# A 2D spectral filter on one core: the inverse transform along H split into even and odd frequencies

## The chip, the cores and the metric

One core of a Trainium2 chip runs the whole kernel. The metric is the device time of one execution in microseconds. The engines are TensorE (PE, with its weight loads as PEld), VectorE (DVE), ScalarE (ACT), GpSimd (POOL) and SyncE (SP), which issues the transfers.

## What is computed

The input is `x`, 2 images of 128 x 128 positions with 768 channels in 8 blocks of 96, all float32. Four spectral layers follow each other. Each transforms along H and W, mixes the channels of a block at every frequency with a two-layer network, shrinks softly, transforms back and adds its input:

```python
xf  = rfft2(x, axes=(1, 2))                         # layers 0 to 2
o1r = relu(ein(xr, w1[0]) - ein(xi, w1[1]) + b1[0]); o1i = relu(ein(xi, w1[0]) + ein(xr, w1[1]) + b1[1])
o2r = ein(o1r, w2[0]) - ein(o1i, w2[1]) + b2[0];     o2i = ein(o1i, w2[0]) + ein(o1r, w2[1]) + b2[1]
x   = irfft2(softshrink(o2r) + 1j * softshrink(o2i), s=(H, W)) + x
# layer 3: the same with one real network on f.real - f.imag (a Hartley transform)
```

The kernel transforms once, stays in the frequency domain for all four layers, and transforms back once.

## The kernel before, in words

A *unit* is one image and one block of 96 channels; there are 16. The loop runs over the 8 blocks, and its body holds the two images. For each unit the stages are:

- **A and B**, the forward transforms along W (L468) and H (L483 to L486): products of 128x128 and 128x64 blocks with constant matrices.
- **The layers** (L492 to L613): products of 64x64 quadrants (three layers) and of 96 columns (the Hartley layer), with the shrinking on VectorE (L767, L769), ReLU on ScalarE (L727) and biases on GpSimd. One step in each layer handles the two edge columns (`add_edges`, L776 to L795).
- **T**, the turn: TensorE transposes the spectrum `S` (L667), ScalarE and VectorE copy it out of PSUM into `ZT` (`take_turn`), so that the 128 frequencies of H lie on the partitions.
- **C**, the inverse along H (L678): for every channel one product of `ZT[:, c, :]` (128 frequencies of H x 128 rows of W) as weights with `idft_h` (128 x 128). Four channels fill one PSUM bank of 512 columns, 24 banks a unit, in four banks in turn (6, 7, 3, 4). ScalarE takes the even ones, VectorE the odd ones (`take_c`), into `V[w, h, c]`, which lies over `S`. TensorE waits for the copy of the bank four before (`c_taken`), and for the copies of T that read the banks used first (`t_taken`).
- **D**, the inverse along W (L690, L692), 17 chunks of four rows of H, with ScalarE's copies of odd parts, VectorE's sums and differences (L862 to L865) and the stores. It begins when all of C's copies are done.

What sets the order: each engine has one program, in the order in which it is written, and engines wait for each other by counting semaphores. There is no scheduler. A product in float32 stands in the trace as two records of a weight load and a matmul.

Of the kernel before, what the change touches and what calls it, by code (L numbers as in the profile page):

```python
# [8 lines left out]
ALU = mybir.AluOpType  # L9
ACT = mybir.ActivationFunctionType  # L10

P = 128
H = W = 128
KW = W // 2 + 1
HALF = H // 2
NSUM = HALF + 1
CB = 96
# [12 lines left out]

CONST_SHAPES = [("dft_w", P), ("dft_h", P), ("idft_h", P), ("idft_w_sum", P), ("idft_w_diff", P), ("identity", P),
                ("edge_a", CB), ("edge_lower", CB), ("edge_upper", CB), ("sign", W_COLS), ("hartley_sign", 3 * CB),
# [18 lines left out]
N_B = 3 * N_G  # L51
N_C = CB // 4
POS = np.array([0, HALF] + list(range(1, HALF)))
# [53 lines left out]
T_EDGE = T_TILES.index((EDGES, 0))  # L107
T_BANKS = (0, 1, 2, 7, 3, 4, 5)
N_TT = len(T_TILES)
# [35 lines left out]
def constants():  # L145
    def cos(a):
        return np.cos(2 * np.pi * (a % 128) / 128)

    def sin(a):
        return np.sin(2 * np.pi * (a % 128) / 128)  # L150
    n = np.arange(128)
    k65, k63 = np.arange(65), np.arange(1, 64)
    m = {}
    m["dft_w"] = np.hstack([cos(np.outer(n, POS)), -sin(np.outer(n, POS[2:]))])

    c_h = cos(np.outer(k65, n))
    c_h[[0, 64]] *= 0.5
    s_h = sin(np.outer(k63, n))
    m["dft_h"] = np.vstack([c_h, s_h])
    m["idft_h"] = np.hstack([cos(np.outer(n, k65)), sin(np.outer(n, k63))])  # L160

# [34 lines left out]
def spectral_layers(nc, x, w, par, hw, hpar, consts, out, n_img, n_blk):  # L196
    n_unit = n_img * n_blk
    with ExitStack() as ctx:
        def sb(name, shape):
            return ctx.enter_context(nc.sbuf_tensor(name, shape, F32))  # L200

        def sem(name):
            return ctx.enter_context(nc.semaphore(name))

        const = sb("const", [P, CONST_COLS])
        mat, at = {}, 0
# [9 lines left out]
        V = St[:, 0:P * CB].rearrange("p (h c) -> p h c", c=CB)  # L216
# [4 lines left out]
        ZT = Tt[:, 4 * CB:4 * CB + CB * P].rearrange("p (c s) -> p c s", s=P)  # L221
# [8 lines left out]
        odd = [odd_t[:, 4 * i * CB:4 * (i + 1) * CB].rearrange("p (h c) -> p h c", c=CB) for i in range(2)]  # L230
        E = sb("E", [P, 3, P])
        mark = sb("mark", [1, N_STEP])

# [8 lines left out]
        bank = ctx.enter_context(nc.psum_tensor("bank", [P, 8, 512], F32))  # L242
# [16 lines left out]
        t_done, t_taken = sem("t_done"), [sem("t_taken_act"), sem("t_taken_dve")]  # L259
        c_done, c_taken = sem("c_done"), [sem("c_taken_act"), sem("c_taken_dve")]  # L260
        d_done, odd_ready, rows_ready = sem("d_done"), sem("odd_ready"), sem("rows_ready")
# [17 lines left out]
        def c_bank(j):  # L279
            return bank[:, (6, 7, 3, 4)[j % 4], :]  # L280

# [14 lines left out]
        def take_b(copy, j, e):  # L296
# [3 lines left out]
            copy(o.rearrange("p k s -> p (k s)"), b_bank(j)[:, 0:n]).then_inc(b_taken[e], 1)  # L300

        def take_c(copy, j, e):
            copy(V[:, :, 4 * j:4 * j + 4],
                 c_bank(j).rearrange("p (c h) -> p h c", h=P)).then_inc(c_taken[e], 1)

# [151 lines left out]
        def _(pe):  # L457
            mm = pe.matmul
# [184 lines left out]
            def inverse(u):  # L643
                for q, (g, t) in enumerate(T_TILES):
                    p, n = GROUPS[g]
# [19 lines left out]
                    v = part_b(g) if t == 2 else SA[:, p + t * n:min(p + (t + 1) * n, KW), :]  # L665
# [3 lines left out]
                for j in range(N_C):  # L669

                    needed = {0: T_EDGE, 1: T_EDGE + 2, 2: T_EDGE + 3, 3: T_EDGE + 4, (P - CB) // 4: N_TT - 1}.get(j)
                    if needed is not None:
                        for e in range(2):
                            pe.wait_ge(t_taken[e], u * t_copies(N_TT - 1, e) + t_copies(needed, e))
                    if j >= 4:
                        pe.wait_ge(c_taken[j % 2], u * (N_C // 2) + ((j - 4) // 2 + 1))
                    for i in range(4):
                        last = mm(c_bank(j)[:, i * P:(i + 1) * P], ZT[:, 4 * j + i, :], mat["idft_h"],  # L678
                                  start=True, stop=True)
                    last.then_inc(c_done, 1)  # L680
                for e in range(2):
                    pe.wait_ge(c_taken[e], (u + 1) * (N_C // 2))
                for k in range(NCHUNK):
# [21 lines left out]
        def _(act):  # L705
# [24 lines left out]
            with act.Fori(0, n_blk) as block_of:  # L730
                for image in range(n_img):
# [14 lines left out]
                    for q in range(N_TT):  # L746
                        if t_engine(q) == 0:
                            act.wait_ge(t_done, u * N_TT + (q + 1))
                            take_turn(copy, q, 0)
                    for j in range(0, N_C, 2):  # L750
                        act.wait_ge(c_done, u * N_C + (j + 1))
                        take_c(copy, j, 0)
                    for k in range(NCHUNK - 1):
# [7 lines left out]
        def _(dve):  # L761
# [9 lines left out]
            def add_edges(u, s, parts, factor):  # L771
# [19 lines left out]
                for v, e, col in sums:  # L791
                    f = factor if len(parts) == 2 else mat["mirror"][:, col:col + 1]
                    dve.scalar_tensor_tensor(v[:, :, 0:1], e[:, :, 0:1], f, v[:, :, 0:1], ALU.mult, ALU.add)
                    last = dve.scalar_tensor_tensor(v[:, :, 1:P], e[:, :, 1:P][:, :, ::-1], f, v[:, :, 1:P],
                                                    ALU.mult, ALU.add)  # L795
                last.then_inc(edge_done, 1)
# [29 lines left out]
            with dve.Fori(0, n_blk) as block_of:  # L826
                for image in range(n_img):
# [15 lines left out]
                    for q in range(N_TT):  # L843
                        if t_engine(q) == 1:
                            dve.wait_ge(t_done, u * N_TT + (q + 1))
                            take_turn(dve.tensor_copy, q, 1)
                    for j in range(1, N_C, 2):
                        dve.wait_ge(c_done, u * N_C + (j + 1))
                        take_c(dve.tensor_copy, j, 1)
                    for k in range(NCHUNK):  # L850
# [79 lines left out]
```

## Time and profile before

| | |
|---|---|
| time, 3 runs | 5550.69 us (5549.49 to 5551.19) |
| profiled execution, its own time | 5550.65 us |
| its span | 5548.8 us |
| mean granted TensorE clock | 0.997 |
| busy PE / PEld / DVE / ACT / POOL | 97% / 54% / 59% / 31% / 52% |
| chain that ended last | PE 96%, DVE 2%, issue 1%, ACT 1% |
| instructions | 124179 |

How to read it: busy shares are means over stages that are bound by different engines, and matmuls overlap each other, so PE's 97% is no peak rate. The chain is followed back from the last instruction, at each step to what released it; its share by line says where the span was spent, not what would be won there. For a single stage, the timeline of one unit gives starts and lengths, and in brackets how long the engine had been idle before and who released it.

### The profile page before, as it was taken

What the parts mean: (1) busy time and instruction counts of PE and PEld (TensorE: products, weight loads), DVE (VectorE), ACT (ScalarE), POOL (GpSimd) and SP (SyncE); (2) the same over time, 40 slices, a digit from 0 to 9 for tenths busy, and PEclk for the clock granted to TensorE, in tenths of its full rate; (3) what the DMA queues carried; (4) which work ended last, traced back from release to release, by engine and by line L of the source; (5) the groups of instructions that cost most, each with busy time, mean ns of one, the idle gap of its engine ahead of it and who ended that gap; (6) DMA issues with size and microseconds to landing.
All of it is one profiled execution on the core that took longest, in us unless ns stands there. A gap on an engine that the chain in (4) does not pass through costs nothing.

```text
span 5548.8 us, 124179 instructions
## 1 busy us (share of the span) xinstructions
PE 5363.2 (97%) x45904; PEld 2997.9 (54%) x45904; DVE 3267.0 (59%) x5517; ACT 1745.2 (31%) x3448; POOL 2862.3 (52%) x2310
## 2 busy tenths in 40 slices
PE   6999999999999999999999999999999999999999
PEld 4464464645647456474564745647455474554745
DVE  5565656656566565665656556565565655656556
ACT  2242332423324233242332423324233242332423
POOL 3826628265282753817537174371744727447173
PEclk9999999999999999999999999999999999999999
DMA  4022040220402204021040210303113030120401
GB/s 104 5 52 51 1 102 2 52 51 1 102 2 52 51 1 102 2 60 43 9 95 2 70 33 19 85 2 79 25 27 76 2 90 13 38 66 1 98 6 46
DMA packets 569937, 238.39 MB, mean 43 GB/s; under 512 B 561008, under 2 KB 563056, under 8 KB 569328
## 3 DMA queue, kind: packets, MB, share of 16 engines
q1 hardware_dynamic: 569328, 230.07, 17.5%
q8 instruction: 406, 6.65, 0.5%
q14 instruction: 203, 1.66, 0.1%
HBM read 129.36 MB, written 100.66 MB: 41 GB/s over the span
## 4 chain that ended last, share of the span: by engine, by line
PE 96%; DVE 2%; issue 1%; ACT 1%; DMA 0%; SPq 0%; POOL 0%; DVEq 0%; ACTq 0%; POOLq 0%
PE bank L492 56%; PE bank L468 6%; PE bank L678 6%; PE bank L483 4%; PE bank L613 4%; PE bank L692 3%; PE bank L690 3%; PE bank L667 3%; PE bank L607 2%; PE bank L605 2%; PE bank L606 2%; PE bank L485 2%; DVE S L769 1%; DVE S L767 1%; ACT O L727 0%
## 5 line engine op out<-in xcount | busy, mean ns | idle before, releaser
L492 PE MATMUL bank<-S,M 64*64 64x512 f32 (+1 forms) x15552 | 1830.2, 555 | 59.8 <-DVE S L769 30.4
L492 PE MATMUL bank<-O,M 64*64 64x512 f32 (+1 forms) x15552 | 1826.9, 556 | 1.6
L767 DVE SCALAR_TENSOR_TENSOR S<-bank,prm,S 128x512 f32<-128x512 f32 x1152 | 858.0, 745 | 1349.0 <-PE bank L492 1349.0
L727 ACT ACTIVATE O<-bank,prm 128x512 f32<-128x512 f32 (+1 forms) x1296 | 803.2, 650 | 2307.9 <-PE bank L492 2269.4
L492 PEld LDWEIGHTS bank<-S,M 64*64 64x64 f32 x15552 | 736.0, 133 | 1030.1 <-issue 1006.1
L492 PEld LDWEIGHTS bank<-O,M 64*64 64x64 f32 x15552 | 740.0, 133 | 827.3 <-issue 808.6
L429 POOL TENSOR_SCALAR S<-S,prm 128x1024 f32<-128x1024 f32 (+1 forms) x432 | 1132.0, 2620 | 0.5
L421 POOL TENSOR_TENSOR mark<-const 1x1 f32<-1x1 f32 x576 | 107.1, 186 | 1611.7 <-PE bank L492 1332.8
L769 DVE SCALAR_TENSOR_TENSOR S<-bank,prm,S 128x512 f32<-128x512 f32 x1152 | 864.9, 751 | 40.6
L432 POOL TENSOR_SCALAR S<-S,prm 128x512 f32<-128x512 f32 x384 | 596.7, 1554 | 0.0
L395 POOL TENSOR_TENSOR w_in<-w_in,const 128x768 f32<-128x768 f32 x16 | 23.5, 1467 | 990.6 <-DMA par_in<-par 990.6
L707 ACT ACTIVATE T<-bank 65x260 f32<-65x260 f32 (+5 forms) x1184 | 397.9, 405 | 237.3 <-DVE T L833 156.7
L468 PE MATMUL bank<-const,X 128*128 128x128 f32 x3072 | 361.2, 282 | 63.7 <-POOL X L333 38.9
L468 PEld LDWEIGHTS bank<-const,X 128*128 128x128 f32 x3072 | 358.8, 199 | 64.8 <-POOL X L333 38.9
L707 ACT ACTIVATE S<-bank 128x512 f32<-128x512 f32 (+1 forms) x416 | 238.3, 573 | 458.7 <-PE bank L678 213.4
L429 POOL TENSOR_SCALAR S<-S,hprm 96x1024 f32<-96x1024 f32 x144 | 377.3, 2620 | 0.0
L678 PE MATMUL bank<-const,T 128*128 128x128 f32 x3072 | 345.7, 275 | 0.0
L678 PEld LDWEIGHTS bank<-const,T 128*128 128x128 f32 x3072 | 344.3, 192 | 0.0
L727 ACT ACTIVATE O<-bank,hprm 96x512 f32<-96x512 f32 (+1 forms) x288 | 171.0, 643 | 533.2 <-PE bank L608 533.2
L767 DVE SCALAR_TENSOR_TENSOR S<-bank,hprm,S 96x512 f32<-96x512 f32 x256 | 189.6, 740 | 145.6 <-PE bank L613 145.6
L340 POOL TENSOR_TENSOR X<-T 128x384 f32<-128x384 f32 (+1 forms) x264 | 268.3, 1016 | 8.9 <-DMA T<-x 8.9
L300 DVE COPY S<-bank 128x512 f32<-128x512 f32 (+1 forms) x208 | 135.9, 660 | 226.4 <-PE bank L483 166.8
(69 smaller groups left out, 4928.8 us busy)
## 6 DMA issues: line engine op xcount, KB each, us to landing
T<-x SPq DMA_DIRECT2D x68, 768.0 KB, 8.9
T<-x SPq DMA_DIRECT2D x34, 1536.0 KB, 14.0
out<-ring_own SPq DMA_DIRECT2D x256, 192.0 KB, 3.1
out<-O SPq DMA_DIRECT2D x240, 192.0 KB, 3.0
w_in<-w SPq DMA_DIRECT2D x48, 384.0 KB, 2.9
hw_in<-hw SPq DMA_DIRECT2D x16, 144.0 KB, 2.6
out<-O SPq DMA_DIRECT2D x16, 144.0 KB, 2.2
const<-consts SPq DMA_DIRECT2D x1, 889.0 KB, 11.4
```

The source lines that it names most:

```text
L340: eng.tensor_tensor(X[:, :, h0:h0 + n].rearrange("p c s -> p s c"), a, b, ALU.add)
L429: last = pool.tensor_scalar(v, v, q[0:rows, col_a:col_a + 1], None, ALU.add)
L432: last = pool.tensor_scalar(v, v, q[:, 7:8], None, ALU.add)
L468: last = mm(a_bank(j)[:, i * P:(i + 1) * P], X[:, 4 * j + i, :], mat["dft_w"], start=True, stop=True)
L483: last = mm(o, T[:, (p + i, k_upper)[t], 0:P], mat["dft_h"], start=True, stop=True)
L492: return mm(o[c * NB:(c + 1) * NB, 0:n], m[r * NB:(r + 1) * NB, col:col + NB], v[r * NB:(r + 1) * NB], start=start, stop=stop)
L613: mm(mlp_bank(n + i)[0:CB, 0:cols], HM[0:CB, HM_2], O1[s % 2][0:CB, i, 0:cols], start=True, stop=True).then_inc(mlp_done, 1)
L678: last = mm(c_bank(j)[:, i * P:(i + 1) * P], ZT[:, 4 * j + i, :], mat["idft_h"], start=True, stop=True)
L707: return act.activation(o, i, ACT.Copy)
L727: act.activation(O1[s % 2][0:rows, t, 0:n], mix_bank(t)[0:rows, 0:n], ACT.Relu, bias=bias).then_inc(o1_ready, 1)
L767: dve.scalar_tensor_tensor(v, y, q[0:rows, hi:hi + 1], v, ALU.max, ALU.add).then_inc(upper_added, 1)
L769: dve.scalar_tensor_tensor(v, y, q[0:rows, lo:lo + 1], v, ALU.min, ALU.add).then_inc(mlp_taken, 1)
```

## The change

The inverse along H is computed for even and odd frequencies apart. The even ones give a function of h that comes back after 64 rows, the odd ones one that comes back with the other sign, so rows h and h + 64 are a sum and a difference of the same two values; by the symmetry of cosine and sine the kernel needs each only in a quarter. The frequencies of H are reordered, even ones first (`HF`), so that even ones lie on partitions 0 to 63 of `ZT` and odd ones on 64 to 127.

- On TensorE a channel's product of 128x128 with 128 columns becomes four of 64x64 quadrants with 64 columns each: two halves of W times even and odd. Eight channels form a group, 12 groups a unit; the even part of a group fills one bank, the odd part another. The four banks serve as two pairs. A group waits for VectorE's release of the group two before.
- On ScalarE all 12 groups pass: one row of 8 elements is copied into `V`, and the whole odd part (512 elements) into a new buffer `odd_h`, of which there are two. From the third group on, ScalarE waits for VectorE's release too.
- On VectorE all 12 groups pass, after ScalarE: a copy of 8 elements, a sum and a difference of 32 x 8, and a sum and a difference of 31 x 8, each of the even part in PSUM and the odd part in `odd_h`, written to `V` in runs of 8 channels, two of them in reverse order of rows.
- The mirrored sum of `add_edges` is cut into two, since mirroring now stays within the even and within the odd half.

```diff
-                    if j >= 4:
-                        pe.wait_ge(c_taken[j % 2], u * (N_C // 2) + ((j - 4) // 2 + 1))
-                    for i in range(4):
-                        last = mm(c_bank(j)[:, i * P:(i + 1) * P], ZT[:, 4 * j + i, :], mat["idft_h"],
-                                  start=True, stop=True)
+                    if j >= 2:
+                        pe.wait_ge(c_taken, u * N_C + (j - 1))
+                    if needed is not None or j >= 2:
+                        pe.nop(nofuse=True)
+                    for i in range(C_CH):
+                        for half in range(2):
+                            rows = slice(half * HALF, (half + 1) * HALF)
+                            for r in range(2):
+                                last = mm(c_bank(j)[r][rows, :, i], ZT[r * HALF:(r + 1) * HALF, C_CH * j + i, rows],
+                                          mat["idft_h"][r * HALF:(r + 1) * HALF], start=True, stop=True)
...
-                    for j in range(0, N_C, 2):
+                    for j in range(N_C):
                         act.wait_ge(c_done, u * N_C + (j + 1))
-                        take_c(copy, j, 0)
+                        if j >= 2:
+                            act.wait_ge(c_taken, u * N_C + (j - 1))
+                        odds = c_bank(j)[1]
+                        copy(V[:, HALF + HALF // 2, C_CH * j:C_CH * (j + 1)], odds[:, HALF - 1, :])
+                        copy(odd_h[j % 2][:, :, :], odds).then_inc(c_odd, 1)
...
-                    last = dve.scalar_tensor_tensor(v[:, :, 1:P], e[:, :, 1:P][:, :, ::-1], f, v[:, :, 1:P],
-                                                    ALU.mult, ALU.add)
+                    for cols in (slice(1, HALF), slice(HALF, P)):
+                        last = dve.scalar_tensor_tensor(v[:, :, cols], e[:, :, cols][:, :, ::-1], f, v[:, :, cols],
+                                                        ALU.mult, ALU.add)
...
-                    for j in range(1, N_C, 2):
-                        dve.wait_ge(c_done, u * N_C + (j + 1))
-                        take_c(dve.tensor_copy, j, 1)
+                    for j in range(N_C):
+                        dve.wait_ge(c_odd, u * N_C + (j + 1))
+                        even, odds, v = c_bank(j)[0], odd_h[j % 2], V[:, :, C_CH * j:C_CH * (j + 1)]
+                        q = HALF // 2
+                        dve.tensor_copy(v[:, q, :], even[:, q, :])
+                        dve.tensor_tensor(v[:, 0:q, :], even[:, 0:q, :], odds[:, 0:q, :], ALU.add)
+                        dve.tensor_tensor(v[:, q + 1:HALF + 1, :][:, ::-1, :], even[:, 0:q, :], odds[:, 0:q, :], ALU.subtract)
+                        dve.tensor_tensor(v[:, HALF + 1:HALF + q, :], even[:, q + 1:, :], odds[:, q:HALF - 1, :], ALU.add)
+                        dve.tensor_tensor(v[:, HALF + q + 1:, :][:, ::-1, :], odds[:, q:HALF - 1, :], even[:, q + 1:, :],
+                                          ALU.subtract).then_inc(c_taken, 1)
```

The line numbers shift (L678 becomes L686, L303 and ScalarE's copies become L863 to L867 and L714). On VectorE, at the end of T and the start of C, the program before reads as follows (`bank` is PSUM, `T` holds `ZT`, `S` holds `V`):

```order
L315 COPY T<-bank 128x32x3 [waits t_done]
L316 COPY T<-bank 128x96x3
L845 REGISTER_ALU
L320 COPY T<-bank 128x64x8 [waits t_done]
...
L303 COPY S<-bank 128x128x4 [waits c_done] x12
L852 ISA
L856 ISA [waits odd_ready]
```

and the changed program at the same place:

```order
L323 COPY T<-bank 128x64x8 [waits t_done]
L860 ISA
L863 COPY S<-bank 128x8 [waits c_odd]
L864 TENSOR_TENSOR S<-bank,odd_h 128x32x8
L865 TENSOR_TENSOR S<-bank,odd_h 128x32x8
L866 TENSOR_TENSOR S<-bank,odd_h 128x31x8
L867 TENSOR_TENSOR S<-odd_h,bank 128x31x8
L860 REGISTER_ALU
L863 COPY S<-bank 128x8 [waits c_odd]
```

Twelve copies that waited for TensorE became twelve groups of five instructions that wait for ScalarE. On TensorE the start of C read

```order
L667 MATMUL bank<-const,S 128x128 x3
L674 REGISTER_ALU
L678 MATMUL bank<-const,T 128x128 [waits t_taken_dve,t_taken_act]
L678 MATMUL bank<-const,T 128x128 x3
...
L676 ISA
L678 MATMUL bank<-const,T 128x128 [waits c_taken_act]
L678 MATMUL bank<-const,T 128x128 x3
L678 MATMUL bank<-const,T 128x128 [waits c_taken_dve]
```

with the first wait for a copy at the fifth bank, after 16 products, and reads now

```order
L670 MATMUL bank<-const,S 128x128 x3
L677 REGISTER_ALU
L686 MATMUL bank<-const,T 64x64 [waits t_taken_act,t_taken_dve]
L686 MATMUL bank<-const,T 64x64 x31
L677 REGISTER_ALU
L677 REGISTER_ALU [waits t_taken_act]
L686 MATMUL bank<-const,T 64x64 [waits t_taken_dve]
L686 MATMUL bank<-const,T 64x64 x31
L679 ISA
L686 MATMUL bank<-const,T 64x64 [waits c_taken]
```

where the first wait for a release stands at the third group, after 64 quadrant products (16 channels, as before).

## Rows read from the trace of the kernel before

**Rows 1.** The page: granted clock in 40 slices; chain that ended last, by line.

```profile
PEclk9999999999999999999999999999999999999999
...
PE bank L492 56%; PE bank L468 6%; PE bank L678 6%; PE bank L483 4%; PE bank L613 4%; PE bank L692 3%; PE bank L690 3%; PE bank L667 3%; PE bank L607 2%; PE bank L605 2%; PE bank L606 2%; PE bank L485 2%; DVE S L769 1%; DVE S L767 1%; ACT O L727 0%
```

**Rows 2.** Timeline of stage C: start, length, engine, line, count [idle before <-releaser].

```profile
339.45 21.52 PEld L678 LDWEIGHTS bank<-const,T 128*128 128x128 f32 x192
339.56 21.60 PE L678 MATMUL bank<-const,T 128*128 128x128 f32 x192
339.76 0.64 ACT L707 ACTIVATE T<-bank 128x256 f32<-128x256 f32 x2 [0.21 <-PE bank L667]
...
342.44 0.60 ACT L707 ACTIVATE S<-bank 128x512 f32<-128x512 f32 x1 [1.19 <-PE bank L678]
...
361.20 0.69 DVE L303 COPY S<-bank 128x512 f32<-128x512 f32 x1 [1.09 <-PE bank L678]
362.00 0.30 PEld L690 LDWEIGHTS bank<-S,const 128*128 128x128 f32 x2 [1.04 <-issue]
```

**Rows 3.** Windows: stretch, length, busy PE, PEld, DVE, ACT, POOL; clock, DMA.

```profile
339.45:361.16 21.71, 21.71 (x195) 21.52 (x193) 8.17 (x12) 7.91 (x15) 0.00 (x0) 1.00 0.01 2
```

**Rows 4.** Timeline: 64x64 quadrants in an edge step, and the first after stage B.

```profile
116.15 0.65 PE L492 MATMUL bank<-S,M 64*64 64x128 f32 x16
...
118.04 0.13 PEld L492 LDWEIGHTS bank<-S,M 64*64 64x64 f32 x1 [0.85 <-issue]
...
118.08 0.32 PE L492 MATMUL bank<-S,M 64*64 64x128 f32 x1
118.09 0.13 PEld L492 LDWEIGHTS bank<-O,M 64*64 64x64 f32 x1
...
86.79 0.27 PE L486 MATMUL bank<-const,T 128*64 128x128 f32 x1
86.99 0.66 PE L492 MATMUL bank<-S,M 64*64 64x512 f32 x4
```

**Rows 5.** Groups by line and shape: count, busy us, mean ns, idle before, releaser.

```profile
L492 PE MATMUL bank<-S,M 64*64 64x512 f32 x13824 | 1747.3, 590 | 29.4 <-ACT O L727 23.2
...
L707 ACT ACTIVATE T<-bank 65x260 f32<-65x260 f32 x384 | 147.1, 383 | 157.4 <-DVE T L833 156.7
...
L794 DVE SCALAR_TENSOR_TENSOR S<-E,const,S 128x127 f32<-128x127 f32 x48 | 43.0, 896 | 0.0
```

**Rows 6.** Timeline of stage D: ScalarE's odd part, VectorE's sums and differences.

```profile
363.44 0.41 ACT L707 ACTIVATE odd<-bank 128x288 f32<-128x288 f32 x1 [2.54 <-PE bank L692]
...
363.98 0.26 DVE L862 COPY O<-bank 128x96 f32<-128x96 f32 x1 [2.09 <-ACT odd L707]
364.15 0.45 DVE L864 TENSOR_TENSOR O<-bank,odd 128x288 f32<-128x288 f32 x1
...
364.52 0.45 DVE L865 TENSOR_TENSOR O<-bank,odd 128x288 f32<-128x288 f32 x1
...
365.35 0.56 DVE L864 TENSOR_TENSOR O<-bank,odd 128x384 f32<-128x384 f32 x1 [0.39 <-ACT odd L707]
...
365.82 0.55 DVE L865 TENSOR_TENSOR O<-bank,odd 128x384 f32<-128x384 f32 x1
```

**Rows 7.** Timeline of stage A: a handoff from VectorE to ScalarE.

```profile
41.35 0.42 DVE L833 TENSOR_SCALAR T<-bank 64x260 f32<-64x260 f32 x1
41.81 0.65 ACT L707 ACTIVATE T<-bank 65x260 f32<-65x260 f32 x2 [39.66 <-DVE T L833]
```

**Rows 8.** Waits: who waited for whom, us in total, times, longest.

```profile
DVE S L767 <- PE bank L492: 1349.0, 384, 14.0
...
PE bank L483 <- ACT T L707: 24.7, 16, 1.5
```

**Rows 9.** Windows at the first loop turn: a pause of PE, and what follows.

```profile
724.20:727.64 3.44, 0.01 (x2) 0.01 (x1) 1.36 (x4) 0.46 (x2) 0.00 (x0) 0.90 0.98 246
727.64:733.70 6.06, 6.06 (x28) 6.06 (x29) 2.08 (x6) 2.47 (x5) 0.00 (x0) 0.50 0.80 200
```

More of the change, by code:

```diff
@@ L29 @@
 PAR_COLS, HPAR_COLS = 9, 5
-CONST_SHAPES = [("dft_w", P), ("dft_h", P), ("idft_h", P), ("idft_w_sum", P), ("idft_w_diff", P), ("identity", P),
+CONST_SHAPES = [("dft_w", P), ("dft_h", P), ("idft_h", HALF), ("idft_w_sum", P), ("idft_w_diff", P), ("identity", P),
                 ("edge_a", CB), ("edge_lower", CB), ("edge_upper", CB), ("sign", W_COLS), ("hartley_sign", 3 * CB),
@@ L51 @@
 N_B = 3 * N_G
-N_C = CB // 4
+C_CH = 8
+N_C = CB // C_CH
+HF = np.array(list(range(0, H, 2)) + list(range(1, H, 2)))
 POS = np.array([0, HALF] + list(range(1, HALF)))
@@ L158, in constants @@
     s_h = sin(np.outer(k63, n))
-    m["dft_h"] = np.vstack([c_h, s_h])
-    m["idft_h"] = np.hstack([cos(np.outer(n, k65)), sin(np.outer(n, k63))])
+    m["dft_h"] = np.vstack([c_h, s_h])[:, HF]
+    even, odds = HF[:HALF], HF[HALF:]
+    m["idft_h"] = np.vstack([np.hstack([cos(np.outer(even, n[0:33])), sin(np.outer(even, n[1:32]))]),
+                             np.hstack([cos(np.outer(odds, n[0:32])), sin(np.outer(odds, n[1:33]))])])
     edge = cos(np.outer(POS[:2], n))
@@ L231, in spectral_layers @@
         E = sb("E", [P, 3, P])
+        odd_h = [sb(f"odd_h{i}", [P, HALF, C_CH]) for i in range(2)]
         mark = sb("mark", [1, N_STEP])
@@ L259, in spectral_layers @@
         t_done, t_taken = sem("t_done"), [sem("t_taken_act"), sem("t_taken_dve")]
-        c_done, c_taken = sem("c_done"), [sem("c_taken_act"), sem("c_taken_dve")]
+        c_done, c_odd, c_taken = sem("c_done"), sem("c_odd"), sem("c_taken")
         d_done, odd_ready, rows_ready = sem("d_done"), sem("odd_ready"), sem("rows_ready")
@@ L279, in c_bank @@
         def c_bank(j):
-            return bank[:, (6, 7, 3, 4)[j % 4], :]
+            return [bank[:, b, :].rearrange("p (c h) -> p h c", h=HALF) for b in ((6, 7), (3, 4))[j % 2]]
         def d_banks(k):
@@ L300, in take_b @@
             copy(o.rearrange("p k s -> p (k s)"), b_bank(j)[:, 0:n]).then_inc(b_taken[e], 1)
-        def take_c(copy, j, e):
-            copy(V[:, :, 4 * j:4 * j + 4],
-                 c_bank(j).rearrange("p (c h) -> p h c", h=P)).then_inc(c_taken[e], 1)
         def take_turn(copy, q, e):
@@ L669, in inverse @@
                 for j in range(N_C):
-                    needed = {0: T_EDGE, 1: T_EDGE + 2, 2: T_EDGE + 3, 3: T_EDGE + 4, (P - CB) // 4: N_TT - 1}.get(j)
+                    needed = {0: T_EDGE + 2, 1: T_EDGE + 4, (P - CB) // C_CH: N_TT - 1}.get(j)
                     if needed is not None:
@@ L674, in inverse @@
                             pe.wait_ge(t_taken[e], u * t_copies(N_TT - 1, e) + t_copies(needed, e))
-                    if j >= 4:
-                        pe.wait_ge(c_taken[j % 2], u * (N_C // 2) + ((j - 4) // 2 + 1))
-                    for i in range(4):
-                        last = mm(c_bank(j)[:, i * P:(i + 1) * P], ZT[:, 4 * j + i, :], mat["idft_h"],
-                                  start=True, stop=True)
+                    if j >= 2:
[8 more added lines that the diff above has]
+                                          mat["idft_h"][r * HALF:(r + 1) * HALF], start=True, stop=True)
                     last.then_inc(c_done, 1)
-                for e in range(2):
-                    pe.wait_ge(c_taken[e], (u + 1) * (N_C // 2))
+                pe.wait_ge(c_taken, (u + 1) * N_C)
                 for k in range(NCHUNK):
```

## The prediction

> **What bounds the kernel now.** The chain that ended last is 96% PE (first table), and the line that the change replaces, L678, holds 6% of the span [rows 1]. A share is no price, so I read the stage. There are 16 units (8 blocks, 2 images), all alike; I take the first, where the inverse along H ("C") runs from 339.45 to 362.00 [rows 2]. In it PE takes 192 matmul records, two for each of 96 channels, in 21.6 us, back to back: one every 0.112 us, 1.79 us for 8 channels. ScalarE and VectorE empty one bank each in those 1.79 us, in 0.60 and 0.69, and wait 1.19 and 1.09 for PE before it. Behind the last matmul stands a drain of some 0.8 us: last copy, wait, first weight load of the stage along W [rows 2]. So C costs 22.55 us a unit, 361 in all, is bound by PE, and all copies but the last are hidden. GpSimd does nothing there and the granted clock is full [rows 3].
>
> **PE's part.** A channel was one 128x128 product; it becomes four of 64x64 with 64 columns, 64 records for a group of 8 channels. Such quadrants run in this kernel at 128 and 512 columns. At 128 columns, 16 records take 0.65 us [rows 4]: take off one record of 128 columns (0.27) and the 0.05 by which the last of a set trails the first, and three steps of 0.11 remain. So a set of four, one to a quadrant, goes every 0.11 us, side by side. Records of 512 and 128 columns last 0.59 and 0.27 [rows 4, 5], 0.833 ns a column; 64 columns save 0.053. A set of 64 columns would thus step by 0.057 us, 16 sets by 0.91: half of 1.79, if weight loads keep up. Four quadrants' loads, of 0.13 each, start between 118.04 and 118.09 [rows 4], so they overlap. The bound below is 0.057, that above the 0.11 of the row itself; I take the lower, as loads and matmuls of four quadrants are both seen beside each other. Going over from 128x64 to 64x64 records left 0.20 us between two starts [rows 4], 0.09 more than a step; C's first load so moves from 339.45 to 339.65.
>
> **What takes PE's place.** The copies grow. VectorE now has five instructions a group for all 12 groups, ScalarE two, and four banks serve as two pairs, so PE starts group j only when VectorE is through with j-2 (before: four banks, each freed by one copy, the engines in turn). The prices are those of the stage along W, where VectorE adds and subtracts a bank and an SBUF tile as it will now [rows 6]:
> - VectorE alone: starts of 384 elements are 0.47 apart, of 288 0.37, so 1.04 ns an element and 0.07 to 0.08 fixed. A group is 8 + 256 + 256 + 248 + 248 elements: 0.08 + 0.34 + 0.34 + 0.33 + 0.33, say 1.43 us apart; from the first start to the last end 1.50, as the last lasts 0.41 (0.55 for 384, less 136 elements). That is less than PE's 1.79 was.
> - The round trip, from "VectorE through with j-2" to the same for j. First weight load after the last copy 0.11 (361.89, 362.00 [rows 2]); load and trail of the fourth quadrant 0.10 (118.04 to 118.09, where records last 0.32 for 0.27 [rows 4]); 15 steps 0.86; last record 0.22 (0.27 less 0.05): 1.29 to the end of the products. ScalarE 0.04 later; its 8-element copy goes 0.08 ahead (0.41 for 288 elements is 0.17 fixed [rows 6], and two of 0.38 take 0.65, so a pair overlaps by 0.10 [rows 5, 7]), the copy of 512 takes 0.60 [rows 2]. VectorE 0.04 later. Both handoffs pass one wait, as at 41.77 to 41.81 [rows 7]; where two waits stand in a row it was 0.13 (363.85, 363.98 [rows 6]). Then 1.50. Sum 1.29 + 0.04 + 0.68 + 0.04 + 1.50 = 3.55 us for two groups.
>
> So **the round trip binds**, not an engine: 1.77 a group, against 1.43 for VectorE and 0.91 for PE, and against 1.79 before. The new wait on ScalarE, for VectorE's release of its buffer, names the group before the last, the same that PE has waited for; it has come when ScalarE reads it. Behind VectorE's wait on ScalarE only its own next groups are queued.
>
> **The unit's sum.** Group 0's products end at 339.65 + 0.10 + 0.86 + 0.22 = 340.82 (339.65 is the load's start, so no 0.11); VectorE starts 0.76 later, at 341.58, and ends at 343.08. Group 1's products end 0.91 after group 0's, but VectorE is free only at 341.58 + 1.43 = 343.01, so it ends at 344.51. Group 11 is five trips on: 344.51 + 5 x 3.55 = 362.26; the stage along W starts 0.11 later, at 362.37 instead of 362.00. ScalarE's last turn copy ends at 340.4 [rows 2], before it is in the way. That is +0.37 a unit, 16 times: +6 us.
>
> **Edits at nothing.** The permuted constants change no shape. The mirrored sums at the edges are cut in two: two more VectorE instructions at each of 64 edge steps (one in the last layer), 0.08 at their fixed part, 0.9 if as slow as L794's 127 elements [rows 5]. They hide in VectorE's wait for PE in the layers, 1349 us over 384 waits [rows 8], 3.5 us each, and PE needs their result a layer later; uncovered they would cost 64 x 2 x 0.08 = 10 to 64 x 2 x 0.9 = 115 us. The stages after C keep their order and work.
>
> The profiled execution took 5550.65 us (span 5548.8, 1.85 around it), 0.04 under the median of the runs. **Forecast: 5550.65 + 6 = 5557 us**, no change. Every 0.1 us on the round trip is worth 0.6 us a unit, some 9.6 in all; an error of 0.15 in my sum gives 5543 to 5571.
>
> **Rivals.**
> - *A set costs what the row says, 0.11, also at 64 columns*: weight loads or starts bind instead of columns. Group 0's products end 0.78 later, the trip is 4.33, group 1 ends at 345.60 and the next stage starts at 367.36: +5.36 x 16 = 86, **5636**. For it: no row shows quadrant records faster than four in 0.11 over several sets. Against: single loads stand 0.01 to 0.05 apart [rows 4]. It decides the sign as soon as a set costs over 0.061 (0.004 x 15 on six trips of 16 units, 5 us on top of the 6). The Trainium skill, "TensorE: Matmul & The Clock Gate", section "Wait — 56ns, not 53.3ns?", says that the start of one matmul to that of the next never drops below about 25 ns, however few the columns. By it a set would take 0.10 and the time would be about 5621. No row here shows such a floor for matmuls in separate quadrants, nor a long stretch below it.
> - *VectorE becomes the bound and the round trip closes*: 12 groups at 1.43 from 341.58, 0.07 for the last end, 0.11: 358.92, 3.1 us earlier, 49 in all, **5501**. For it: VectorE's own sum is solid. Against: the trip would have to shrink by 0.69, more than all its handoffs (0.04 + 0.04 + 0.11).
> - *The clock falls in C.* PE would be busy about half of it, in bursts with pauses of 0.5 and 1.2 us in turn. After a pause of 3.4 us at a loop turn the granted clock was 0.50 for 6 us (28 records, 0.216 each) [rows 9]. At that lower level (1.2 of 2.4 GHz) the trip is 4.6 and C is 7.1 us longer; the stage behind would lose 1.5 to 3 more: some 9 x 16, **5700**. Against: PE pauses for 1.5 us in each unit [rows 8], and the clock reads 9 in all slices of the page [rows 1].
> - *The quadrants don't run side by side*, so the product isn't halved: 64 steps of 0.057, 3.65 us a group, +24 a unit, 5930. The 16 records in 0.65 us speak against it.
>
> The Trainium skill, "VectorE: DVE Perf Modes", gives in its section on the TRN2 errata 120 cycles, besides its elements, for a VectorE instruction from PSUM. At 0.96 GHz that is 0.39 us for 256 elements, where the starts in the rows give 0.34; by it the trip would be 0.18 longer and the time 5578. The measured starts decide.
>
> **How the numbers follow.** The forecast (the trip binds, 5543 to 5571) has 0.60, VectorE bound or a shorter trip 0.10, dear sets 0.20, the clock 0.08, serial quadrants 0.02. The range 5530 to 5638 holds the forecast, the dear sets and half of the faster case: 0.85. 0.2% (11 us, so 5540 and 5562) is about what a measurement of this kernel can tell from no change. Of the forecast's 0.60, 0.04 lies under it, 0.38 within and 0.18 over. Faster: 0.10 + 0.04 = 0.14; same 0.38; slower 0.18 + 0.30 = 0.48.
>
> **What would show it.** Right: the records of L686 in bursts of about 1 us for 64, with pauses of 0.5 and 1.2 in turn that end on VectorE; VectorE's groups in pairs 1.43 apart, then a pause of 0.69; 22.9 us from the end of the turns to the stage along W. Wrong at PE: bursts of 1.7. Wrong at the trip: no pause on VectorE. Wrong by the clock: 0.50 there. VectorE instructions dearer with runs of 8 elements than with whole rows would also break the sum.

## The result, and the profile after

The changed kernel takes **5603.22 us** (median, 5599.83 to 5608.93), the kernel before 5550.09 on the same chip: a ratio of 1.0098, 95% interval 1.0085 to 1.0111, so 53 us slower. The range (5530 to 5638) holds it. The forecast of 5557, "no change", misses it by 46 us: no run of the changed kernel comes under 5599, none of the kernel before over 5554. The profiled execution took 5600.88 us, with a span of 5599.1 and a mean granted clock of 0.992 (before 0.997).

The page of after, first the transfers of instructions (packets, MB, share), then the chain that ended last by engine and by line:

```profile
q8 instruction: 478, 7.83, 0.6%
...
PE 91%; DVE 4%; issue 2%; ACT 2%; DMA 0%; SPq 0%; POOL 0%; DVEq 0%; ACTq 0%; POOLq 0%
PE bank L495 56%; PE bank L471 6%; PE bank L486 4%; PE bank L616 4%; PE bank L697 3%; PE bank L699 3%; PE bank L670 3%; PE bank L610 2%; PE bank L686 2%; PE bank L608 2%; PE bank L609 2%; PE bank L488 2%; ACT odd_h L714 1%; DVE S L864 1%; DVE S L867 1%
```

Against [rows 1], the products of stage C (L678, now L686) fell from 6% of the chain to 2%; ScalarE's and VectorE's new instructions came in, and "issue", time in which the engine waited for nothing that the profile shows, rose from 1% to 2%. Before, the line on instructions read 406 packets and 6.65 MB.

Where the 53 us went is read from the first weight loads of the stages, over all units (means in us, worked out from the trace):

| stretch | before | after | over the kernel |
|---|---|---|---|
| C, to the first load of the stage along W (D) | 22.55 | 24.12 (22.61 to 25.90) | 1.57 x 16 = 25 |
| D, to the next unit's first load | 22.47 | 23.71 | 1.24 x 15 = 19 |
| from there to C | 298.91 | 299.23 | 0.32 x 16 = 5 |

That is 49 of the 50.3 us between the two spans. In the last row 0.20 a unit is the change of form in front of C: from the last weight load of the turn to C's first there are 0.31 us, where there were 0.11. The rest has two causes, one in C and one behind it.

**In C.** Timeline of TensorE's weight loads in after (start, length, line, form, count, idle before), in the unit that begins C at 2768.52, where nothing disturbs it:

```profile
2775.56 1.05 PEld L686 LDWEIGHTS bank<-const,T 64*64 64x64 f32 x64 [1.10 <-issue]
2776.94 1.05 PEld L686 LDWEIGHTS bank<-const,T 64*64 64x64 f32 x64 [0.33 <-issue]
2779.09 1.05 PEld L686 LDWEIGHTS bank<-const,T 64*64 64x64 f32 x64 [1.10 <-issue]
```

and in the second unit:

```profile
694.46 1.10 PEld L686 LDWEIGHTS bank<-const,T 64*64 64x64 f32 x64 [0.33 <-issue]
696.61 1.05 PEld L686 LDWEIGHTS bank<-const,T 64*64 64x64 f32 x64 [1.05 <-issue]
698.02 0.57 PEld L686 LDWEIGHTS bank<-const,T 64*64 64x64 f32 x29 [0.36 <-issue]
700.10 1.59 PEld L686 LDWEIGHTS bank<-const,T 64*64 64x64 f32 x99 [1.51 <-issue]
703.22 0.54 PEld L686 LDWEIGHTS bank<-const,T 64*64 64x64 f32 x27 [1.52 <-issue]
704.22 0.66 PEld L686 LDWEIGHTS bank<-const,T 64*64 64x64 f32 x37 [0.46 <-issue]
```

The first are the bursts that the prediction drew: 64 loads, pauses in turn, 3.53 us for two groups. In the second unit the burst that began at 698.02 breaks off after 29 loads, goes on 1.51 us later, and breaks again 126 loads on (99 and 27), for no copy and no semaphore. Over all units such breaks stand 126 loads apart, 0.2 to 1.9 us from load to load; two units (from 2768.52 and 4154.66) have none, and their C takes 22.62 and 22.61. 126 loads and 126 matmuls are nearly one block of instructions: the change adds 18,432 records in C (1152 a unit) and 72 packets of 16 KB, 256 instructions each. The trace ties the stops to these packets: each of the 42 breaks ends 1.2 to 1.7 us after one has landed. The transfers within C of the first unit, after and then before:

```profile
q8 instruction: 6, 0.10, 1.8%
```

```profile
q8 instruction: 2, 0.03, 0.7%
```

**Behind C.** Windows of after (start and end, length, busy PE, PEld, DVE, ACT, POOL with counts, granted clock, DMA share and GB/s): C and D of the first unit, a piece of that D, then D of the undisturbed unit, and the end of the last groups of C in the unit that begins it at 3460.15:

```profile
338.36:361.91 23.55, 14.79 (x769) 13.35 (x768) 17.46 (x61) 8.63 (x26) 0.00 (x0) 1.00 0.02 4
361.91:382.60 20.69, 20.69 (x60) 12.18 (x61) 13.44 (x28) 6.78 (x14) 0.00 (x0) 0.92 0.71 182
...
362.53:365.90 3.37, 3.37 (x7) 1.86 (x6) 0.98 (x3) 0.41 (x1) 0.00 (x0) 0.50 0.00 0
...
2791.14:2812.50 21.36, 20.94 (x66) 12.45 (x66) 15.35 (x32) 7.76 (x16) 0.00 (x0) 1.00 0.81 208
...
3478.90:3483.77 4.87, 4.23 (x149) 3.88 (x139) 2.94 (x10) 1.33 (x4) 0.00 (x0) 0.50 0.02 7
```

Just behind C the clock reads 0.50, the lower of its two levels (1.2 of 2.4 GHz). It does so in 9 of the 16 units; before, it did so only at loop turns, as in [rows 9]. D takes 1.69 us longer then, and up to 3.4 in the second image, where the low stretch is mostly longer. Ahead of it TensorE has paused for the last copies of C: 2.27 to 2.72 us from the last product to D's first load in every unit, where before it was 0.84 [rows 2]. In eight of the nine units the clock falls in that pause or behind it. In one, the last line of the windows, it falls 7.15 us ahead of D, inside C and ahead of the pause; that is the C with the longest time (25.90), its stops of 1.3 and 0.6 us stand just ahead, and its last 64 loads take 1.82 us instead of 1.05.

### The profile page after: what moved, and what is told of

The parts are those of the page before. It is cut to its first block, busy times and chain, and to the rows that moved or that the text cites. A ratio compares the mean times of both kernels' runs of the same rounds, so it can differ in the third digit from the quotient of the medians.

```text
span 5599.1 us, 144339 instructions
## 1 busy us (share of the span) xinstructions
PE 5272.9 (94%) x55120; PEld 2874.0 (51%) x55120; DVE 3447.2 (62%) x6397; ACT 1756.0 (31%) x3640; POOL 2857.3 (51%) x2310
## 4 chain that ended last, share of the span: by engine, by line
PE 91%; DVE 4%; issue 2%; ACT 2%; DMA 0%; SPq 0%; POOL 0%; DVEq 0%; ACTq 0%; POOLq 0%
PE bank L495 56%; PE bank L471 6%; PE bank L486 4%; PE bank L616 4%; PE bank L697 3%; PE bank L699 3%; PE bank L670 3%; PE bank L610 2%; PE bank L686 2%; PE bank L608 2%; PE bank L609 2%; PE bank L488 2%; ACT odd_h L714 1%; DVE S L864 1%; DVE S L867 1%
## 5 line engine op out<-in xcount | busy, mean ns | idle before, releaser
L714 ACT ACTIVATE T<-bank 65x260 f32<-65x260 f32 (+5 forms) x1184 | 397.1, 405 | 242.1 <-DVE T L845 161.3
L686 PE MATMUL bank<-const,T 64*64 64x64 f32 x12288 | 232.7, 222 | 114.5 <-DVE S L867 102.3
L714 ACT ACTIVATE S<-bank 128x512 f32<-128x512 f32 (+2 forms) x416 | 157.5, 379 | 464.5 <-PE bank L686 219.1
L686 PEld LDWEIGHTS bank<-const,T 64*64 64x64 f32 x12288 | 210.0, 135 | 137.7 <-issue 133.1
```

What stands on the lines that cost most here:

```text
L686: last = mm(c_bank(j)[r][rows, :, i], ZT[r * HALF:(r + 1) * HALF, C_CH * j + i, rows], mat["idft_h"][r * HALF:(r + 1) * HALF], start=True, ...
L714: return act.activation(o, i, ACT.Copy)
```

## The experiments

Two theories at first. *Supply*: TensorE runs out of instructions in C. *Idle clock*: TensorE is busy only some 60% of C, and the clock falls for that.

**e1_tall: half the instructions by taller weights.**

```diff
-                        for half in range(2):
-                            rows = slice(half * HALF, (half + 1) * HALF)
-                            for r in range(2):
-                                last = mm(c_bank(j)[r][rows, :, i], ZT[r * HALF:(r + 1) * HALF, C_CH * j + i, rows],
-                                          mat["idft_h"][r * HALF:(r + 1) * HALF], start=True, stop=True)
+                        for r in range(2):
+                            last = mm(c_bank(j)[r][:, :, i], ZT[r * HALF:(r + 1) * HALF, C_CH * j + i, :],
+                                      mat["idft_h"][r * HALF:(r + 1) * HALF], start=True, stop=True)
```

> One part of the change is redone: each channel is two products of 64x128 weights (even and odd frequencies, all 128 rows of W at once) instead of four of 64x64, with the same 64 columns, banks, copies and waits. Stage C then has 384 weight loads and 384 matmuls a unit instead of 768 and 768. Supply theory (the trace of after shows PE stopping for 0.2 to 1.9 us every 126 weight loads, and a 16 KB instruction transfer each 3.5 to 4.1 us in C where before had one each 10.7): the stops go, C takes 22.6 us in every unit as in the two units of after without stops, the granted clock in the stage along W is 1.00 again, and the time is 5550.65 + 16 x 0.14 = 5553 us (5548 to 5560). Idle-clock theory (PE is busy only some 60% of C, which lets the clock fall whatever the instructions do): bursts and pauses are as long as now, the clock still reads 0.50 behind C, time 5590 to 5605. If the two tall tiles don't run side by side, bursts are 1.7 us and the time is 5630 or more.

Measured: 5878.66 us, ratio 1.0577 (1.0552 to 1.0603). The third case of the expectation came true: the two tall tiles don't run side by side. 64 records take 3.79 us, 0.057 each; the whole products of the same 16 channels took 32 records at 0.112, about as long. TensorE binds the round trip, and the clock falls inside C (below, in the last section). Nothing follows for the two theories.

**e2_pairs4: the round trip opened, instructions as they are.**

```diff
-            return [bank[:, b, :].rearrange("p (c h) -> p h c", h=HALF) for b in ((6, 7), (3, 4))[j % 2]]
+            return [bank[:, b, :].rearrange("p (c h) -> p h c", h=HALF) for b in ((6, 7), (3, 4), (5, 0), (1, 2))[j % 4]]
-        odd_h = [sb(f"odd_h{i}", [P, HALF, C_CH]) for i in range(2)]
+        odd_h = [sb(f"odd_h{i}", [P, HALF, C_CH]) for i in range(4)]
-                    if j >= 2:
-                        pe.wait_ge(c_taken, u * N_C + (j - 1))
+                    if j >= 4:
+                        pe.wait_ge(c_taken, u * N_C + (j - 3))
```

> The changed kernel with four pairs of banks and four odd_h buffers instead of two, quadrants as they are: the round trip between TensorE and VectorE is opened. Trip theory alone (the round trip of 3.55 us for two groups is what binds C): VectorE binds instead at 1.38 us a group, C takes 19.6 us, 5505 us. Supply theory: the instructions of C stay 1536 a unit, and come at 256 each 3.7 us at best, so 6 x 3.7 = 22 us or more; C stays at 22 to 25 us with stops of PE inside its bursts, and the time is 5570 to 5605.

Measured: 5586.23 us, ratio 1.0063 (1.0048 to 1.0079). TensorE's weight loads of its first unit:

```profile
339.68 4.24 PEld L686 LDWEIGHTS bank<-const,T 64*64 64x64 f32 x264 [0.17 <-issue]
345.26 1.95 PEld L686 LDWEIGHTS bank<-const,T 64*64 64x64 f32 x126 [1.33 <-issue]
348.95 1.96 PEld L686 LDWEIGHTS bank<-const,T 64*64 64x64 f32 x126 [1.74 <-issue]
352.37 2.00 PEld L686 LDWEIGHTS bank<-const,T 64*64 64x64 f32 x126 [1.45 <-issue]
355.76 1.95 PEld L686 LDWEIGHTS bank<-const,T 64*64 64x64 f32 x126 [1.40 <-issue]
360.58 0.30 PEld L697 LDWEIGHTS bank<-S,const 128*128 128x128 f32 x2 [2.87 <-DVE S L867]
```

With no copy to wait for, the bursts follow the blocks: 126 loads, then a stop of 1.3 to 1.7 us, 3.4 to 3.7 us in all. Over all units there are 72 such stops, and each ends 1.2 to 1.6 us after a 16 KB packet of instructions has landed. C takes 22.55 in the mean (20.89 to 24.65), not 19.6. Supply is what holds it; the round trip alone doesn't. What this kernel loses against before, it loses mostly behind C: D takes 24.45 to the next unit, and the clock falls there in 15 of the 16 units, in two of them already among the stops, 6.3 and 3.1 us ahead of D, where the last pause is 2.3.

**e5_half: the round trip as it is, half the instructions, steps unchanged** (the products of rows 64 to 127 of W are left out).

```diff
-                        for half in range(2):
+                        for half in range(1):
```

> The changed kernel with only half of the quadrant products: those for rows 0 to 63 of W; rows 64 to 127 are left out. The other half of the array would have run beside them, so a group still takes 16 steps of 0.058 us and the round trip stays at 3.53 us, with the same copies and the same pause before the stage along W; only the number of instructions on TensorE in stage C is halved (384 weight loads and 384 matmuls a unit). Supply theory: the stops every 126 weight loads go, C takes 22.6 us in every unit instead of 24.1 in the mean, 1.5 x 16 = 24 us less than after's 5603: some 5579, and what is left over 5550 is the clock behind C (it still falls there because of the pause of 2.3 us). If the stops come from something else (the clock, the copies), C stays at 24 and the time at 5600.

Measured: 5564.91 us (5536.69 to 5582.90), ratio 1.0026 (1.0009 to 1.0042). Two groups of weight loads, and the window of C:

```profile
341.90 1.04 PEld L686 LDWEIGHTS bank<-const,T 64*64 64x64 f32 x32 [1.54 <-issue]
343.28 1.04 PEld L686 LDWEIGHTS bank<-const,T 64*64 64x64 f32 x32 [0.34 <-issue]
```

```profile
338.42:360.72 22.30, 13.56 (x385) 12.34 (x385) 17.47 (x61) 8.62 (x26) 0.00 (x0) 1.00 0.01 2
```

Bursts and pauses are those of after, the stops are gone, and C takes 22.30 in all 16 units. Half of the quadrants also stand idle here; but e3_tall_pairs4 below has half the instructions too, with TensorE busy nearly throughout, and no stop either. With the packets in e2_pairs4 that settles C: the stops come with the number of instructions. The time fell below what was expected because the clock fell behind C in only one unit of the profiled execution (5539.49 us); its executions read 0.989 to 1.000 of granted clock, and the slowest has the lowest.

**e10_half_pairs4: neither round trip nor supply** (the edits of e2_pairs4 and e5_half together).

> Four pairs of banks with four odd_h buffers, and only half of the quadrant products (rows 64 to 127 of W are left out), so half the instructions: neither the round trip nor, by the supply theory, the instructions can bind. Then VectorE does: 12 groups at 1.38 us, first start some 2.9 us after C's first load, 0.2 to the stage along W: C takes 19.6 us without stops (with the round trip it was 22.3, with all instructions 22.6 in the mean, 20.9 to 24.7). If C stays at 22 or more, something else than supply and round trip holds it. Time by that: 5550 - 2.9 x 16 = 5504, and up to 25 more for the clock behind C, which the pause there still lowers in some units.

Measured: 5533.38 us, ratio 0.9969 (0.9958 to 0.9981). C takes 18.61 in every unit, with VectorE's groups back to back:

```profile
340.93 0.17 DVE L863 COPY S<-bank 128x8 f32<-128x8 f32 x1 [1.53 <-ACT odd_h L714]
...
342.31 0.16 DVE L863 COPY S<-bank 128x8 f32<-128x8 f32 x1
```

1.38 us apart, as expected; VectorE's first start stands 1.9 us behind C's first load, not 2.9, which was a slip of that expectation. TensorE now pauses 4.28 us ahead of D, and the clock falls there in all 16 units: D to the next unit's first load takes 24.71 instead of 22.47. That puts the time 4 us over the expected 5504 to 5529.

**e6_filled: the pause behind C filled.**

```diff
+                for _ in range(2):
+                    mm(bank[:, 5, :], mat["identity"], const[:, 0:512], start=True, stop=True)
                 pe.wait_ge(c_taken, (u + 1) * N_C)
```

> The changed kernel with two products of 128x128 weights and 512 columns more (constants into a bank that nobody reads) behind the last group of C, where TensorE otherwise pauses 2.3 to 2.7 us for the last copies before the stage along W; they last some 1.7 us. Theory: that pause, nearly three times before's 0.84, is what lowers the granted clock in the stage along W in 10 of 16 units (with the longest stops in C). Then the clock reads 1.00 in the stage along W in nearly all units, from its first load to the next unit's first load it is 20.75 us again in image 0, and the time falls by 10 to 20 us to 5583 to 5593; the stops in C stay. If the low activity inside C lowers the clock, or the stops there do, nothing changes: 5600 to 5606.

Measured: 5579.43 us, ratio 1.0055 (1.0042 to 1.0069), 24 us under after. TensorE at the end of the first C, and the window of the D that follows:

```profile
360.33 0.70 PE L690 MATMUL bank<-const 128*128 128x512 f32 x1
362.30 1.55 PE L690 MATMUL bank<-const 128*128 128x512 f32 x3 [1.27 <-issue]
363.69 0.65 PE L699 MATMUL bank<-S,const 128*128 128x288 f32 x2
```

```profile
363.69:384.40 20.71, 20.71 (x68) 12.39 (x67) 15.00 (x31) 7.27 (x15) 0.00 (x0) 1.00 0.79 201
```

A stop even splits the four records here, and still the clock behind C reads 1.00 in all 16 units; D to the next first load is 22.57, and C, with its stops, 23.99. Over the whole span its five executions read 0.996 to 0.998, those of after 0.991 to 0.993. So it was the pause at the end that lowered the clock behind C: the stops and the bursts in C are as they were. In single units stops can do it as well, as in C from 3460.15 of after and in two units of e2_pairs4; here they did not.

**e8_pause: that pause in the kernel before.**

```diff
+                        if j == N_C - 1:
+                            for i, cols in enumerate((512, 512, 256)):
+                                dve.tensor_copy(hold[:, i, 0:cols], c_bank(j)[:, 0:cols])
                         take_c(dve.tensor_copy, j, 1)
```

> The kernel before with VectorE's last copy of C held back by three copies of 512, 512 and 256 elements into a tile that nobody reads, 1.56 us by 1.04 ns an element and 0.08 each: TensorE's pause before the stage along W grows from 0.84 to 2.4 us, with no quadrant and no more instructions on TensorE. Theory (that pause is enough to lower the granted clock in the stage along W): 1.56 x 16 = 25 us, and 1.7 us more in some 10 of 16 units, 17 us: 5592 (5585 to 5600), clock 0.50 for some us behind C. Rival (the pause alone does nothing to the clock; stops or low activity in C do): 5575.

Measured: 5588.69 us, ratio 1.0072 (1.0057 to 1.0088). The first product of D and a window from 0.8 us behind it:

```profile
363.24 0.72 PE L691 MATMUL bank<-S,const 128*128 128x288 f32 x2 [2.40 <-DVE S L304]
```

```profile
364.00:384.70 20.70, 20.70 (x60) 11.93 (x59) 14.25 (x29) 7.02 (x15) 0.00 (x0) 0.92 0.76 194
```

No quadrant in C, no stop, TensorE busy until then, and the same 0.92; the clock falls there in 12 of the 16 units. The pause costs itself (1.5 us a unit), and D takes 1.2 us a unit more (23.68 in the mean).

**e3_tall_pairs4** (e1_tall and e2_pairs4 together).

> Both together: 64x128 weights (half the instructions) and four pairs of banks with four odd_h buffers. Supply theory: neither instructions nor the round trip bind any more, VectorE does: first start some 2.9 us after C's first load, 12 groups at 1.38, 0.2 to the stage along W, so C takes 19.6 us instead of 22.48: 5550.65 - 2.9 x 16 = 5505 us (5495 to 5515), clock 1.00 in the stage behind. Idle-clock theory: PE is still busy only some 60% of C, the clock falls behind it and gives back 1 to 3 us a unit: 5520 to 5550.

Measured: 5594.27 us, ratio 1.0079 (1.0065 to 1.0093). TensorE, serial in the tall tiles, binds C:

```profile
339.31 21.66 PE L684 MATMUL bank<-const,T 64*128 64x64 f32 x384
363.24 0.75 PE L695 MATMUL bank<-S,const 128*128 128x288 f32 x2 [2.27 <-DVE S L865]
```

384 records take what 192 took before. Both expectations rested on tiles side by side and fell; but C has no pause at all here, only the 2.27 us at its end, and the clock still falls in D in 9 of the 16 units. It agrees with e8_pause.

**e4_edges: the cut mirrored sum alone, in the kernel before.**

```diff
-                    last = dve.scalar_tensor_tensor(v[:, :, 1:P], e[:, :, 1:P][:, :, ::-1], f, v[:, :, 1:P],
+                    for cols, back in ((slice(1, HALF), slice(HALF + 1, P)), (slice(HALF, P), slice(1, HALF + 1))):
+                        last = dve.scalar_tensor_tensor(v[:, :, cols], e[:, :, back][:, :, ::-1], f, v[:, :, cols],
```

> The kernel before with one part of the change alone: the mirrored sum at the edge columns cut in two (63 and 64 columns, mirrored across the halves, so that the unpermuted order stays). My prediction's step: hidden in VectorE's wait for PE, 5550 us, within 0.1% of before. Rival: uncovered, +10 us at 0.08 us an instruction, up to +115.

Measured: 5548.85 us, ratio 0.9999 (0.9990 to 1.0008). No cost shows, and the interval leaves room for 0.08% at most.

**e7_mixed: a version that avoids both.** Of 16 channels 8 go as quadrants (into banks 6 and 7 or 5 and 0), then 8 as whole products as before, four to a bank (3, 4, 1, 2), copied by ScalarE. `idft_whole` is the old matrix in the new order of frequencies.

```diff
+                for j in range(N_Q):
...
+                    for d in (2 * j, 2 * j + 1):
...
+                        for i in range(4):
+                            last = mm(whole_bank(d)[:, i * P:(i + 1) * P], ZT[:, whole_at(d) + i, :], mat["idft_whole"],
+                                      start=True, stop=True)
```

> A version meant to avoid both: of every 16 channels 8 go as quadrants with sums and differences on VectorE, and 8 as before as whole 128x128 products, which ScalarE copies; whole products stand last. 160 PE instructions per 16 channels instead of 256. PE per 16 channels: 0.94 for the quadrants and 2 x 0.90 for the whole products, 2.74 us; VectorE 1.38, ScalarE 0.67 + 2 x 0.60 = 1.87, so PE binds. Supply theory: 160 instructions per 2.74 us are 58 a us, under the 71 a us (252 in 3.53) that two units of after ran at without a stop, so few stops: C takes 6 x 2.74 + 0.8 = 17.3 us, up to 18.5 with the changes between forms, and PE is busy to its end, so the clock holds: 5550 - 16 x 4 to 5.2 = 5467 to 5486. If supply gives only the 60 a us of the slower units, stops take up to 1 us a unit more: 5500. Rival (any quadrant group in C costs a stop or the clock): 5540 or more.

Measured: 5507.03 us, ratio 0.9923 (0.9909 to 0.9937): faster than both kernels, though less than the 5467 to 5486 expected. There is not one stop, and no low clock behind C; but TensorE needs more:

```profile
338.29 1.16 PE L694 MATMUL bank<-const,T 64*64 64x64 f32 x64
339.38 2.05 PE L703 MATMUL bank<-const,T 128*128 128x128 f32 x16
341.36 1.16 PE L694 MATMUL bank<-const,T 64*64 64x64 f32 x64
```

From one quadrant group to the next 3.07 us, not 2.74. The 0.33 could be the change of form, so it was made half as often.

**e9_mixed2: the same in pieces of 32 channels**, two quadrant groups and then four whole ones.

> The mixed version in larger pieces: of every 32 channels 16 as two quadrant groups in a row and 16 as four whole groups in a row, so TensorE changes between the forms 6 times a unit instead of 12. In the mixed version 16 channels took 3.07 us where steps alone make 2.74; if the 0.33 is the change of form there and back, 32 channels take 5.81 instead of 6.14, C is 1.0 us shorter, 16 us in all: 5491. Supply theory adds a risk: 256 instructions stand in 2.1 us now, with 64 in the 3.6 us behind them; if what lies ready doesn't bridge that, a stop of 0.2 to 1.5 us comes in each piece, 5500 to 5520.

Measured: **5492.08 us**, ratio 0.9896 (0.9879 to 0.9912), the fastest of all.

```profile
338.87 2.19 PE L698 MATMUL bank<-const,T 64*64 64x64 f32 x128
340.99 3.84 PE L707 MATMUL bank<-const,T 128*128 128x128 f32 x32
344.76 2.35 PE L698 MATMUL bank<-const,T 64*64 64x64 f32 x128
347.04 3.84 PE L707 MATMUL bank<-const,T 128*128 128x128 f32 x32
350.81 2.10 PE L698 MATMUL bank<-const,T 64*64 64x64 f32 x128
...
357.36 0.75 PE L719 MATMUL bank<-S,const 128*128 128x288 f32 x2 [0.69 <-ACT S L736]
```

The piece from 338.87 takes 5.89, the one from 344.76, with a stop of 0.26 in its quadrants (2.35), 6.05; the expectation was 5.81. C takes 18.38 in the mean.

## Why the prediction was right, and where it was wrong

The time lies in the range, and the round trip in the undisturbed unit is the one that was forecast. The forecast itself, no change, was wrong: what took most of the 53 us stands in no term of its sum.

- **PE's part: right.** A burst is 64 records in 1.16 us; less one record (0.22) and the trail of a set (some 0.07), 15 steps remain, 0.058 each, against 0.057 forecast. The Trainium skill, "TensorE: Matmul & The Clock Gate", section "Wait — 56ns, not 53.3ns?", gives a floor of about 25 ns from the start of one matmul to the next. The trace of after doesn't agree for separate quadrants: four starts in 0.058 us are 14.5 ns each, and the rival at 5621 fell with it.
- **The round trip: right.** 3.53 us between 2775.56 and 2779.09, against 3.55; VectorE 1.38 a group against 1.43; C 22.62 from first load to first load in the undisturbed unit, against 362.37 - 339.65 = 22.72. e10_half_pairs4 shows the other side of it: open, and with instructions enough, C takes 18.61. The 0.20 by which C's first load moves was right by luck: the text reads 0.09 more than a step from its row and then moves the load by 0.20; measured it is 0.31 between starts, 0.20 more than the 0.11 before.
- **Edge split at nothing: right**, as far as e4_edges can tell.
- **PE's part, "if weight loads keep up": the term that was missing.** I priced records by their length and never by their number. Four times as many instructions in a stage of the same length is 256 in every 3.53 us, where a block comes only every 3.4 us or later. The stops cost some 24 us (C of 24.12 against 22.62 without them, 16 times; the half clock in C of one unit is in it). The page had it in view: transfers of instructions have a row there, and in C of before there were two packets. The Trainium skill, "Runtime: NRT & Kernel Launch", section "Instruction fetch mechanics", says that instructions come in blocks of 16 KiB or 256 and that crossing a boundary is mostly hidden. The blocks agree with the 16 KB packets; "mostly hidden" holds for before, not here.
- **"The stages after C keep their order and work": right, and not enough.** They keep it and run it partly at half clock: 19 us over the kernel. The sum itself contained the pause: 0.04 + 0.68 + 0.04 + 1.50 + 0.11 = 2.37 us from the last products to D, and it was priced as time only. e8_pause shows that such a pause can be paid twice.
- **The clock rival: mostly the wrong place, right kind.** I gave it 0.08 and set it inside C, for the pauses of 0.5 and 1.2 us between bursts (measured 0.22 and 0.99). Those pauses left the clock at 1.00; inside C, ahead of its last pause, it fell in one unit of 16, behind stops. My reason against it, that TensorE pauses for 1.5 us in each unit without harm [rows 8], compared with the wrong pause: the one at C's end is longer. Its price behind C, 1.5 to 3 us, was about right for the units that paid it (1.7 to 3.4).
- **Dear sets, VectorE as the bound, serial quadrants: none came.** The time lies where dear sets would have put it, within 33 us, for other reasons: that the range held was luck. It held because it was drawn wide enough for a rival that didn't come, while the forecast's own 5543 to 5571 missed.

What stays open: why the stops are longer in the second image (C 22.6 to 25.9 there, 23.6 to 24.1 in the first), and why much the same pause lowers the clock in some units and not in others. In the profiled executions 2.3 to 2.7 us did so in 1 unit of 16 (e5_half), in 9 (after, e3_tall_pairs4), in 12 (e8_pause) and in 15 (e2_pairs4), and 4.28 us in all 16 (e10_half_pairs4).

## What to carry to other kernels

When a product is cut into smaller ones, count instructions for each stretch and hold them against the pace at which blocks of them arrive, here 252 in 3.4 to 4.2 us; mixing cut and whole products brought 59 us against the kernel before. A stage that ends with a long chain of copies can leave the next stage a low clock: end it with work whose last copy is short, or fill the pause. The cheapest version found gave each form its place: quadrants where VectorE has time, whole products where instructions are scarce, and few changes between them.

## What the runs showed of the hardware that was not expected

- **Instruction supply binds TensorE.** At 126 loads and 126 matmuls a block, stops in e2_pairs4 make one block each 3.4 to 3.7 us in the first unit, up to 4.2 in others.
- **Tiles of 64x128 don't run side by side, tiles of 64x64 do.** A record of 64 columns steps by 0.057 us in e1_tall and e3_tall_pairs4; four of 64x64 step by 0.058 together.
- **The clock can fall in a stage in which TensorE is nearly always busy.** In e1_tall, C of its third unit:

```profile
1065.00:1105.40 40.40, 37.59 (x385) 37.29 (x384) 18.00 (x61) 8.62 (x26) 0.00 (x0) 0.56 0.00 1
```

  Busy 37.59 of 40.40 us, with one pause of 0.57 before the clock fell and one of 2.26 at the end, and 0.56 granted; in e3_tall_pairs4 the same records without a pause inside C kept 1.00 there. In the undisturbed units of after, bursts on all four quadrants with pauses of 0.22 and 0.99 kept 1.00 too. Busy time of records alone doesn't tell what the clock will do; why is open.
- **A change between 64x64 and 128x128 products** costs some 0.25 to 0.33 us there and back (e7_mixed: 3.07 where steps make 2.74; e9_mixed2: 5.89 for 32 channels against 6.14; 12 changes a unit to 6, 15 us less in all).
